# Listing the slots of experts 2 and 3 ahead of the marks of expert groups 1 to 3

### What does this kernel compute?

```python
G_ek, idx_ek = jax.lax.top_k(Sm.T, k)          # 32 experts, k = 256 tokens each
tokens = xf[idx_ek]
tok_g = tokens.reshape(NUM_GROUPS, GROUP_SIZE, k, H)
up = jnp.einsum('gjkh,ghf->gjkf', tok_g, W_up) + b_up[:, None, None, :]
act = jax.nn.silu(up).reshape(E, k, D_FF)
Eout = jnp.einsum('ekf,efh->ekh', act, W_down) + b_down[:, None, :]
weighted = G_ek[..., None] * Eout
y = jnp.zeros((bs, H), dtype=x.dtype).at[idx_ek.reshape(-1)].add(weighted.reshape(-1, H))
```

### Which lines change?

The slot matmuls of pair 1 on TensorE and its listing on VectorE each move ahead of the work for expert groups 1 to 3. Nothing is added or removed.

```diff
             blocks(0)
             slots(0)
+            slots(1)
             for k in range(1, 4):
                 blocks(k)
-            slots(1)
             pe.wait_ge(blocks_copied, 9)
             pe.wait_ge(pd_ready, 4)
...
             listed(0)
+            listed(1)
             chosen(1)
             for k in range(1, 4):
                 if k < 3:
                     chosen(k + 1)
                 firsts(k)
-            listed(1)
             steps(4, 10)
```

### What does the profiler show before the change?

One profiled execution on the slowest core, in us unless ns is written; L12 is line 12 of the kernel. 1 busy time (PEld: TensorE's weight loads), 2 busy tenths in 40 slices (PEclk: granted clock), 3 DMA queues, 4 the chain that ended last, 5 costly groups with the idle time before them and its releaser, 6 DMA issues.

```text
span 511.8 us, 6766 instructions
## 1 busy us (share of the span) xinstructions
PE 331.8 (65%) x2378; PEld 256.5 (50%) x2378; DVE 289.7 (57%) x899; ACT 162.3 (32%) x300; POOL 232.1 (45%) x220
## 2 busy tenths in 40 slices
PE   4361869999999553656653186676667667677640
PEld 2311635777778442555541065565556556555530
DVE  5479948877877589788778965333333332222100
ACT  4040149544552263111163043222222222222210
POOL 2430008455444011000000358888888878788853
PEclk9775559999999858555576589779977997877885
DMA  8607893100000302422210013333333333333321
GB/s 244 223 18 219 238 270 81 27 2 1 1 2 1 96 15 70 107 64 82 84 42 1 26 31 47 46 47 47 46 48 46 47 44 46 46 46 46 47 22 19
DMA packets 39520, 33.75 MB, mean 66 GB/s; under 512 B 7521, under 2 KB 34455, under 8 KB 39103
## 3 DMA queue, kind: packets, MB, share of 16 engines
q1 hardware_dynamic: 26879, 21.76, 15.2%
q0 software_dynamic: 12608, 11.56, 14.3%
HBM read 21.34 MB, written 11.97 MB: 65 GB/s over the span
## 4 chain that ended last, share of the span: by engine, by line
PE 27%; DVE 25%; POOL 20%; issue 12%; DMA 9%; ACT 6%; POOLq 0%; SPq 0%; DVEq 0%; ACTq 0%
POOL out_dram L598 14%; POOL arC L585 6%; DVE arC L1311 5%; DMA arC<-rows,rowi 4%; PE ps L705 3%; PE ps L718 3%; PE ps L720 3%; PE ps L653 3%; PE ps L706 3%; DVE arB L1311 2%; PE ps L752 2%; DMA out_dram<-arC,toki 2%; DVE oh L1088 2%; DVE mx L1181 2%; PE ps L823 2%
## 5 line engine op out<-in xcount | busy, mean ns | idle before, releaser
L598 POOL DMA_INDIRECT out_dram<-arC,toki x64 | 102.2, 1596 | 27.7 <-issue 16.7
L1429 DVE TENSOR_SCALAR arC<-ps,arC 128x128 f32<-128x128 f32 x64 | 19.5, 346 | 129.8 <-PE ps L900 129.1
L585 POOL DMA_INDIRECT arC<-rows,rowi x64 | 64.3, 1005 | 51.8 <-DVE rowi L1411 33.2
L890 PE MATMUL ps<-arC,arA 128*128 128x256 f32 (+1 forms) x192 | 66.7, 498 | 14.7 <-ACT arC L1049 14.7
L900 PEld LDWEIGHTS ps<-arA,arC 128*128 128x128 f32 (+1 forms) x384 | 61.7, 238 | 6.4 <-issue 2.9
L900 PE MATMUL ps<-arA,arC 128*128 128x128 f32 (+1 forms) x384 | 60.4, 319 | 1.1 <-DVE arC L1429 0.8
L1057 ACT ACTIVATE arC<-ps,bup 128x256 f32<-128x256 f32 (+1 forms) x96 | 42.8, 472 | 43.1 <-PE ps L890 43.0
L890 PEld LDWEIGHTS ps<-arC,arA 128*128 128x128 f32 (+1 forms) x192 | 39.5, 221 | 30.8 <-ACT arC L1049 22.9
L881 PE MATMUL ps<-cf,arC 128*128 128x128 f32 x64 | 15.2, 323 | 44.0 <-DMA arC<-rows,rowi 43.7
L1049 ACT ACTIVATE arC<-ps 128x256 f32<-128x256 f32 x32 | 12.2, 383 | 96.9 <-PE ps L881 96.9
L559 POOL TENSOR_TENSOR arB<-arB,rq 128x512 f32<-128x512 f32 x18 | 18.8, 1042 | 46.5 <-issue 35.8
(11 more groups left out here) (248 smaller groups left out, 716.5 us busy)
## 6 DMA issues: line engine op xcount, KB each, us to landing
out_dram<-arC SPq DMA_DIRECT2D x16, 256.0 KB, 2.3
arC<-keys POOLq DMA_DIRECT2D x2, 1024.0 KB, 6.2
arA<-in_w_up SPq DMA_DIRECT2D x1, 1364.0 KB
arA<-in_w_down SPq DMA_DIRECT2D x1, 1360.0 KB
arA<-factors SPq DMA_DIRECT2D x6, 216.0 KB
cb<-in_const_bf SPq DMA_DIRECT2D x1, 1032.0 KB
rows<-arB SPq DMA_DIRECT2D x1, 1024.0 KB
arC<-rows,rowi POOLq DMA_INDIRECT x64, 2.6
```

The lines of the kernel that those rows point to most:

```text
L585: pool.indirect_dma_start(xg[:, e % 4, h, :], None, table, bass.IndirectOffsetOnAxis(ap=rowi[:, 2 * e + h:2 * e + h + 1], axis=0))\
L598: pool.indirect_dma_start(out, bass.IndirectOffsetOnAxis(ap=toki[:, 2 * n + h:2 * n + h + 1], axis=0), eo[:, n % 4, h, :], None, compute_o ...
L890: mm(ps[0:n, 1 + k, 0:CAP], wup[:, e // GS, k * P:k * P + n], xgT[:, e % 2, :], start=True, stop=True).then_inc(up_ready, 1)
```

### What were the times without the change?

| | |
|---|---|
| time, median of 3 | 514.76 us (512.87 to 515.73) |
| profiled execution, its time | 513.56 us |
| span in the profile | 511.8 us |
| GpSimd, 300 to 330 us | 24.21 us busy |
| VectorE, 270 to 300 us | 24.90 us busy |
| TensorE, 270 to 300 us | 10.68 us busy, granted clock 0.57 |
| TensorE, 300 to 330 us | 21.57 us busy, granted clock 0.94 |
| GpSimd, scatter of rows | 64 issues, mean 1596 ns |
| GpSimd, gather of rows | 64 issues, mean 1005 ns |

### What did the forecast say?

The prediction took GpSimd to set the end from the first scatter, released by the gathers of experts 2 and 3 and expert 0's result. Sum: 514.76 + 2.5 = 517.3 us, range 515.0 to 519.4; faster 0.08, same 0.42, slower 0.50.

### Did it help?

The kernel needs nearly the same time, 0.5% more.

The changed kernel takes 517.72 us (median of 15, 515.75 to 519.63), the kernel before 515.38 us (median of 15, 512.32 to 517.41). The ratio is 1.005, with a 95% interval from 1.0031 to 1.0069: slower by about 1.6 to 3.6 us. The profiled execution took 519.14 us with a span of 517.4 us, against 513.56 and 511.8 before; a single pair of executions differs by more than the medians do. Each trace is measured from a common point, called the mark here: the start of the copy (line 1370) that closes VectorE's marks for group 0. It is at 279.62 us before and at 280.71 after. What is ahead of it is the same program in both, and 1.09 us of difference there is spread between executions.

A forecast was written before the change was run, and what follows sets the result against it.

The forecast's parts named there:

- GpSimd's transfers back to back: From the first scatter on GpSimd sets the end, 0.30 us of issue between transfers, unchanged later; only that scatter's start counts.
- the list for expert 4: VectorE's list for expert 4 moves from 305.8 to 309.3 us, just when GpSimd gets there (309.7), adding little.
- pulling the gathers forward: Gathers of experts 2 and 3 on GpSimd end near 297 us: 6 us off a path only about 1 us later.
- The length of the delay: Slot matmuls and listing (3.32 us) plus 0.15 us handover ahead of the marks move everything behind by about 3.5 us.
- slack at the first scatter: Expert 0's result moves from 302.18 to 305.7 us; with 0.2 us handover the scatter starts at 305.9, not 303.45: +2.5 us.
- strongest case on the other side: TensorE runs the slowly begun stretch at the higher clock, about 3 us come back: 514.0 us; chance of faster 0.08.

### Why was the prediction right in direction, and which of its steps were off?

**The main cause.** The kernel became slower (517.72 us against 515.38) because the listing of experts 2 and 3 (pair 1) on VectorE (2.86 us, and 0.72 us of waiting for its slot matmuls) was put ahead of the marks of expert groups 1 to 3. TensorE may turn the first gathered rows only when those groups' sums and places are copied, so the result of expert 0 came later: 26.84 us behind the end of the marks of group 0 (the start of the copy that closes them), against 22.56. With it came the first scatter, from which GpSimd is the busy engine to the end. With the listing taken out, the row numbers of experts 0 and 1 copied in its place and the gathers kept early, the loss vanished: ratio 0.9999 (0.9982 to 1.0017), against 1.005 (1.0031 to 1.0069) with it. With the listing done three times in that place, the ratio was 1.0147 (1.0115 to 1.0179). With only the slot matmuls of pair 1 moved on TensorE and the listing left where it was, the ratio was 0.9986 (0.9966 to 1.0006).

**What decides is the start of the first scatter.** The prediction took everything behind it as fixed, with GpSimd's transfers back to back. That held to within 1.6 us in single executions: from the first scatter to the last it was 200.9 us before, 201.5 in the changed kernel, 200.0 to 201.6 in the four others. Back to back is not quite true: all six kernels have a few gaps, and in each of them GpSimd waits about 2.5 us ahead of three of the last scatters, mostly for an earlier scatter to land. The prediction also said that the list for expert 4, which moves as well, would still come just in time. It did, by 0.3 us: the list ended at 311.64, GpSimd was through with its scatters at 311.97, and the gather began at 312.28 behind the usual 0.30 us. The Trainium skill ("Perfetto Trace Analysis", "DMA Instruction — SWDGE (GPSIMD)") says that the span of such a transfer in a profile is the writing of its descriptors, not the movement of data. The trace agrees: the gather instructions of the kernel before took 1.0 us on average, and their rows landed 2.6 us after issue (median).

**What pulling the gathers forward is worth.** The prediction said: nothing, as their path stops setting the end as soon as the other one gets longer. It held, and more strictly than it was said. When the changed kernel's gathers of experts 2 and 3 were held back, so that the last ended 7.6 us later, it took 518.06 us, ratio 1.006 (1.0036 to 1.0084), the same loss. Even with the listing taken out and the gathers early, the first scatter came only 0.16 us earlier than before, measured from the end of the marks of group 0. The old order had been close to a tie. The gathers were done at 303.14, and with 0.30 us between two transfers the scatter began at 303.45. The result of expert 0 was ready at 302.18; with 0.90 us until GpSimd starts on it (see below) it would have allowed the scatter at 303.08. So 7.0 us taken off the path of the gathers were worth 0.4 us at most.

**The length of the delay.** The prediction had 3.5 us for the slot matmuls of pair 1, their listing and the handover between the engines. In the changed kernel's trace the list of pair 1 ended 3.58 us behind that of pair 0. The term was right.

**The step that was off: slack at the first scatter.** The prediction counted 0.2 us from VectorE's result to GpSimd's scatter, and so about 1 us of slack that the delay had to use up first. In the changed kernel GpSimd began 0.90 us behind the result (307.55 to 308.45), also 0.90 with the gathers held and with the listing in triplicate (311.96 + 0.61 to 313.47). With 0.90 the slack is 303.45 - 303.08 = 0.37 us, and the sum is 3.58 - 0.37 = 3.2 us, not 2.5. Before, this handover was hidden, as GpSimd was still busy when the result came. But the trace before has two others from VectorE to a waiting GpSimd, 0.85 us at the first gather and 0.27 us at the gather of expert 2, and the prediction took a value below both. The measured loss (1.6 to 3.6 us by the interval of the ratio) holds both sums, so the times alone can't tell them apart; only the trace shows the error. That the medians differ by 2.3 us, nearer to 2.5 than to 3.2, is no support for the 0.2.

**What the profiled pair adds.** In the two traces the first scatter, counted from the end of the marks of group 0, moved by 3.91 us. 3.58 of that is pair 1's pass, and the slack takes 0.37 off. The remaining 0.7 us are 0.41 us ahead of the first listing, which began 2.31 us behind the end of those marks instead of 1.90, and some 0.3 us from the start of the marks of group 1 to the result of expert 0. The first lies ahead of the change, and it goes with TensorE's clock: the slot matmuls of pair 0 ran at a granted clock of 1.00 before and of 0.50 in the changed kernel's trace. It varies between executions: the same code took 2.31 us with only the slot matmuls of pair 1 moved, 1.90 with the listing left out or in triplicate and 2.05 with the gathers held.

**TensorE's clock.** The prediction's strongest case on the other side was that TensorE would run the first expert at its higher clock and give 3 us back. It didn't. Nor could it have given that much: in the kernel before, the turn, the up matmuls and the down matmuls took 0.66, 2.93 and 1.60 us for expert 0, and 0.42, 1.56 and 1.50 us a little later at a granted clock of 1.00, which is 1.7 us less. The next rows are stretches of time, the place copies of groups 1 to 3 and then expert 0; the columns are length, busy time (and count) of TensorE's matmuls and weight loads, VectorE, ScalarE and GpSimd, granted clock, DMA share, GB/s. Kernel before:

```profile
284.30:295.20 10.90, 2.39 (x17) 1.03 (x17) 9.38 (x23) 1.78 (x3) 4.75 (x4) 0.50 0.12 30
295.30:301.60 6.30, 5.52 (x24) 4.07 (x25) 3.68 (x18) 2.07 (x5) 2.54 (x3) 0.68 0.10 26
```

The changed kernel:

```profile
289.40:300.40 11.00, 1.94 (x9) 0.48 (x9) 10.01 (x26) 1.79 (x3) 6.30 (x6) 0.50 0.20 53
300.45:307.00 6.55, 5.94 (x24) 4.33 (x25) 0.56 (x4) 2.14 (x5) 0.00 (x0) 0.61 0.00 0
```

In both, TensorE is mostly idle in the first stretch and its clock is at 0.50, 1.2 GHz of its 2.4. In both it rises only within the work of expert 0, and a little later in the changed kernel's trace: from the last place copy to the result of expert 0 it took 6.97 us before and 7.19 after. Whether these 0.2 us belong to the change stays open: the two other kernels with the listing ahead of the marks took 7.12 and 7.16 us and the one without it 6.92, but the one with the listing where it was took 7.53. They are a small part of the loss in any case. The Trainium skill ("TensorE: Matmul & The Clock Gate", "Part 1: The HAM clock gate") says that the clock goes to full rate only after the engine has been busy for a while; by that rule a stretch of waiting leads to a slow first expert in either order, and the trace agrees.

**Contention.** Gathers beside VectorE's marking might have slowed it. They did not: the product of marks took 0.42 us with gathers beside it in the changed kernel and 0.42 before, and holding the gathers back gave nothing. GpSimd paid a little, and not always: gathers issued during the marking took 0.95 to 1.35 us in the changed kernel, those after it 0.94 to 0.95 before, but with the listing in triplicate four gathers beside the marking took 0.94 to 0.95 too. The Trainium skill ("SBUF — State Buffer", "SBUF: two separate sides") names a port pair that VectorE and GpSimd can only hold one at a time; the longer gathers could come from it, the four short ones show that it doesn't always bite, and no run here isolated it.

### What carries over to other kernels?

Work can be moved ahead of other work of its engine only at the price of all that stands behind it there, so ask of both paths where they meet. Here two paths met 0.4 us apart: shortening one by 7 us was worth nothing, lengthening the other by 3.6 us cost most of it (3.2 us by the trace, 1.6 to 3.6 by the times). And a handover that a busy engine hides in the trace before becomes a term of the sum once that engine has to wait. Take it from the other places in the trace where the engine was idle and released by another, and where they differ, as 0.85 and 0.27 us here, work the sum out with both.

### What did the runs show of the hardware?

- GpSimd's first scatter began 0.89 to 0.90 us behind VectorE's result in all five kernels in which it had to wait for it, after 1.2 to 13.9 us of idling. Its first gather began 0.85 us behind the list that released it (284.38 to 285.23 before). But the gather of expert 2, which also had to wait for its list, began only 0.27 us behind it: 298.18 to 298.45 before, and again 0.27 with the listing in triplicate. A late scatter with the listing left out began 0.24 us behind VectorE's result (491.10 to 491.34), after 2.54 us of waiting. Held back until the sums of group 3 were copied, the gather of expert 2 began 0.76 us behind that copy (299.86 to 300.62). So the length of the wait doesn't decide (0.89 us after 1.24 us, 0.27 after 7.57); what makes the difference was not tested. The rows of the kernel before, timelines of VectorE and GpSimd:

```profile
285.23 1.18 POOL L585 DMA_INDIRECT arC<-rows,rowi  x1 [25.30 <-DVE rowi L1411]
...
298.02 0.16 DVE L1411 SCALAR_TENSOR_TENSOR rowi<-seg,idi 128x4 uint32<-128x4 int32 x1
298.45 0.94 POOL L585 DMA_INDIRECT arC<-rows,rowi  x1 [7.57 <-DVE rowi L1411]
```

- The same twelve matmuls of the first expert took 1.60 to 2.16 us in the six traces, with no difference in their operands. From the first turn of gathered rows to the result of expert 0, TensorE's granted clock was 0.68 in the trace with 1.60 us (the kernel before), 0.61 with 1.82 (the changed kernel) and 0.58 with 2.16 (only the slot matmuls of pair 1 moved).
